# Infini attention's causal mask: from two TensorE matmuls into VectorE's fused add-and-maximum, with new due times for all steps

## The chip, the cores and the metric

One core of one Trainium2 chip runs the whole program. The metric is the device time of one execution in microseconds (us); smaller is better. The engines are TensorE (PE, with its weight load PEld), VectorE (DVE), ScalarE (ACT), GpSimd (POOL) and SyncE (SP, which here only issues DMAs). Each engine runs its own instruction list strictly in order; semaphores tie the lists together.

## The reference, cut to what matters

Six pre-norm residual layers act on x of 4 batches by 256 tokens by 128 channels, in float32: Infini attention, cross attention, a mixture of experts, geometric attention, a wide cross attention and a channel-mixing feed-forward. Only the first is touched by the change in its arithmetic:

```python
N_HEADS = 16; SEG = 64           # T = 256, so four segments; 8 channels a head
causal = jnp.triu(jnp.ones((SEG, SEG), dtype=bool), k=1)
def step(carry, qkv):            # lax.scan over the four segments
    M, z = carry; q, k, v = qkv
    sq = _sigma(q)
    A_mem = jnp.matmul(sq, M) / (jnp.sum(sq * z[:, :, None, :], -1, keepdims=True) + EPS)
    scores = jnp.matmul(q, jnp.swapaxes(k, -2, -1)) * inv_sqrt_dk
    scores = jnp.where(causal, -jnp.inf, scores)
    A_dot = jnp.matmul(jax.nn.softmax(scores, axis=-1), v)
    A_s = beta * A_mem + (1.0 - beta) * A_dot
    ...                          # M and z take in this segment's keys and values
```

## The kernel before, in words

A layer's work on one batch is a chunk: 6 layers by 4 batches, 24 chunks. A chunk is cut into steps (project, maxima0, maxima1, turn_max, exps1, exps0, values, normalise for each group of four heads; prepare, parts, merge, output, scale, to_columns once for each chunk). The table `WHEN` gives each step a due time within its layer; `schedule()` adds the chunk's start (4 for each batch, 16 for each attention layer) and the group number, and sorts. The one sorted list of 774 steps is the order in which every engine runs its share, so a due time moves a step on all engines at once. MOE runs within the spans of CROSS and GEO, FFN within and after WIDE. Engine shares meet in PSUM: "v" jobs are made by PE and taken by DVE, "a" jobs are made by PE and taken by ACT, each in four banks before WIDE; PE may write a bank only when the job four before it has been taken. This is how far PE can run ahead.

In Infini attention a group of four heads runs like this. project puts the queries and keys of the four heads into strips (PE, then ACT). maxima0 and maxima1 each take two heads: PE makes the scores of the four segments (a 128 by 128 block per head: two segments of rows, two of columns) and then adds the causal mask with one bfloat16 matmul per head, the identity times `masks16`; DVE takes the maximum of each row and segment with one tensor_reduce per head (two results per row). turn_max transposes the maxima (PE) and adds them to the query strips (DVE). exps1 and exps0 make the scores again, turned and with the maximum in them (PE), take the exponential (ACT) and cut what lies above the diagonal (POOL). values and normalise finish the group. Beside them run recall, remember and answer, once for each segment but the last: the memory of the scan. remember of a segment waits for DVE's recall of it, and recall and answer wait for DVE's remember.

parts (once per chunk) holds a chain: ACT copies the projections, DVE subtracts (`low_done`), ACT clips and exponentiates (two instructions), DVE makes `sigT` from that. keys_values makes keys and values for the WIDE layer ahead of time during INFINI and CROSS (PE, ACT, and an SP store); fetch reads them back in WIDE.

In geometric attention the mask already goes another way: `BARRED = (GEO,)` sends its maxima through `tensor_tensor_reduce`, which adds the mask to the scores in PSUM and takes the maximum in one pass, one instruction for each of the two row tiles (128 and 256 keys wide).

Of the kernel before, what the change touches and what calls it, by code (L numbers as in the profile page):

```python
# [8 lines left out]
F32R = mybir.dt.float32r  # L9
BF16 = mybir.dt.bfloat16  # L10
U32 = mybir.dt.uint32
# [4 lines left out]
P = 128  # L16
# [34 lines left out]
CONSTANTS = [("ident", 128), ("blocks", D + H), ("iota", 8), ("strip_one", 1)]  # L51
BARRED = (GEO,)
CUT = (INFINI, GEO)
# [16 lines left out]
class Tally:  # L70
# [5 lines left out]
    def next(self, name, by=1):  # L76
# [15 lines left out]
    CROSS: {  # L92
        "prepare": -2.563, "parts": -4.368, "project": -3.74, "maxima1": -3.301, "maxima0": -2.451,
        "turn_max": -2.038, "exps1": -1.411, "exps0": -1.213, "values": -0.309, "normalise": 0.288, "merge": 3.9,
        "output": 5.672, "scale": 6.036, "to_columns": 6.758,
    },
    MOE: {
        "prepare": 7.431, "turn_gates": 8.146, "block0": 8.636, "block1": 8.991, "block2": 9.551, "block3": 9.785,
        "block4": 10.216, "block5": 10.457, "output": 12.372, "scale": 12.974, "to_columns": 13.593,
    },  # L100
    GEO: {
        "compose": -12.479, "prepare": 0.415, "parts": -1.866, "project": -0.99, "maxima0": -0.379, "maxima1": 0.124,
        "turn_max": 0.746, "exps1": 1.52, "exps0": 1.733, "values": 2.648, "normalise": 3.009, "merge": 6.979,
        "output": 7.861, "scale": 8.277, "to_columns": 9.335,
    },
    WIDE: {
        "fetch": 0.232, "prepare": -44.13, "parts": -0.358, "project": 0.3, "maxima0": 1.597, "maxima1": 1.989,
        "exps0": 1.701, "exps1": 2.277, "shares0": 2.341, "shares1": 2.634, "turns0": 3.095, "turns1": 3.566,
        "values": 4.016, "output": 7.264, "output_part": 6.507, "output_later": 0.099, "scale": 7.775,
        "to_columns": 8.491,  # L110
    },
    FFN: {
        "channel": 11.567, "output": 19.407,
    },
# [124 lines left out]
def build(nc, x, ctx_in, tables, to_split, ctx_weights, constants, picks, rounded, kept, out):  # L239
# [29 lines left out]
    with ExitStack() as stack:  # L269
        def sb(name, shape, dt=F32):  # L270
            return stack.enter_context(nc.sbuf_tensor(name, shape, dt))
# [16 lines left out]
        def segment(s):  # L288

            return slice(s % 2 * SEG, s % 2 * SEG + SEG)  # L290
# [10 lines left out]

        ident16 = sb("ident16", [P, P], BF16)

        masks16 = sb("masks16", [P, 2, P], BF16)

        masks = sb("masks", [P, len(MASK_BLOCKS), P])
# [153 lines left out]
        dve_wrote = sem("dve_wrote")  # L460
        POOL_CONSTS, VECTOR_ONES, VECTOR_CONSTS = 10, 6, 15

# [46 lines left out]
        def _(pe):  # L509
# [173 lines left out]
            def maxima(seen, layer, u, c, g, i, t):  # L683
# [466 lines left out]
        def _(dve):  # L1150
# [16 lines left out]
            def make_constants():  # L1167
                dve.wait_ge(consts_loaded, 16)
                dve.tensor_copy(ident16[:], ident).then_inc(vector_consts, 1)
                dve.wait_ge(masks_loaded, 16)  # L1170
                rows = masks[:, MASK_BLOCKS.index("infini_rows"):MASK_BLOCKS.index("infini_rows") + 1, 0:SEG]
                dve.tensor_copy(masks16[:, 0, :].rearrange("p (t k) -> p t k", t=QT), rows.to_broadcast([P, QT, SEG])).then_inc(
                    vector_consts, 1)
                dve.tensor_copy(masks16[:, 1, :], masks[:, MASK_BLOCKS.index("geo_rows"), :]).then_inc(vector_consts, 1)
                dve.wait_ge(scratch_loaded, 16)
# [109 lines left out]
            def maxima(seen, layer, u, c, g, i, t):  # L1285
# [9 lines left out]
                for p in range(2):  # L1295
# [237 lines left out]
```

## Time and profile before

| | |
|---|---|
| median of 3 runs | 447.21 us (446.72 to 447.27) |
| the profiled execution's own time | 448.44 us |
| its span, first to last instruction | 446.7 us |
| mean granted TensorE clock | 0.992 of full |
| PE busy | 415.8 us, 93% |
| DVE busy | 341.0 us, 76% |
| ACT busy | 282.9 us, 63% |
| POOL busy | 159.8 us, 36% |

The stages of the span are, roughly: loading and start to 15 us, INFINI to 106 us (the chunks' `sigT` instructions start at 13.48, 37.48, 59.99 and 83.36), CROSS to about 196 with MOE joining at about 155, MOE and GEO to about 305, WIDE to 436, the last FFN steps to 445. A matmul's duration holds its way through the array, and neighbours overlap, so the distance from one start to the next is its price on PE. The same holds for DVE: an instruction's duration overlaps the next one's start.

### The profile page before, as it was taken

Reading aid. Unit: us, or ns where it says so; the run is one execution under the profiler, and the core shown is the slowest. Engines: PE = TensorE matmul, PEld = TensorE weight load, DVE = VectorE, ACT = ScalarE, POOL = GpSimd, SP = SyncE. Lnnn points to the kernel's source line nnn. Section 1 sums busy time; section 2 is a strip of 40 time slices with the busy share of each in tenths; the row PEclk is TensorE's granted clock in tenths of the full one; section 3 lists DMA queues with packets and bytes.
Section 4 is the critical chain, followed back from the end, with each engine's and each line's share of the span. In section 5 each row is a group of like instructions: output and inputs, shape, how many; then the busy total and the mean of one; then the engine's idle time right before and its main releaser. Section 6 shows DMA issues by size and latency. Waiting matters only on the chain.

```text
span 446.7 us, 11245 instructions
## 1 busy us (share of the span) xinstructions
PE 415.8 (93%) x4092; PEld 318.2 (71%) x4092; DVE 341.0 (76%) x1156; ACT 282.9 (63%) x755; POOL 159.8 (36%) x300
## 2 busy tenths in 40 slices
PE   4699999999999999998889999998999999999886
PEld 3477777777776767675767768766778778688665
DVE  5466878787988998988897899995874965864834
ACT  2347575756889876745343566776887696785822
POOL 3024555454200401001132224443764663554531
PEclk9999999999999999999996999999999999999999
DMA  7811111111112110160000000000022121121001
GB/s 220 351 50 51 49 48 51 48 48 49 49 48 85 58 49 2 48 237 1 1 1 1 1 1 3 1 3 0 22 77 95 48 94 48 49 94 50 1 1 47
DMA packets 10084, 24.39 MB, mean 55 GB/s; under 512 B 944, under 2 KB 4912, under 8 KB 9904
## 3 DMA queue, kind: packets, MB, share of 16 engines
q1 hardware_dynamic: 10032, 23.69, 14.7%
q8 instruction: 34, 0.56, 0.5%
q14 instruction: 18, 0.15, 0.1%
HBM read 14.77 MB, written 8.91 MB: 53 GB/s over the span
## 4 chain that ended last, share of the span: by engine, by line
PE 74%; DVE 18%; ACT 4%; issue 2%; POOL 0%; POOLq 0%; DVEq 0%; ACTq 0%
PE ps L534 62%; PE ps L537 12%; DVE ps L1302 3%; DVE xn L1201 2%; DVE max_strips L1306 2%; DVE wide_max L1290 1%; DVE combine L1262 1%; ACT pq L1020 1%; DVE hidden_a L1274 1%; DVE hidden_b L1278 1%; DVE max_strips L1302 1%; DVE sigT L1240 1%; DVE qk_low L1228 1%; DVE strips L1313 1%; ACT sig_e L970 1%
## 5 line engine op out<-in xcount | busy, mean ns | idle before, releaser
L534 PE MATMUL ps<-strips 32*64 32x64 f32 (+2 forms) x1152 | 68.8, 279 | 9.0 <-DVE max_strips L1302 3.2
L1097 POOL TENSOR_TENSOR pq<-pq,wide_shares 128x1024 f32<-128x1024 f32 x32 | 60.9, 1906 | 40.8 <-DVE wide_shares L1337 40.8
L534 PEld LDWEIGHTS ps<-strips 32*128 32x128 f32 (+1 forms) x1152 | 47.0, 164 | 33.9 <-issue 11.1
L1020 ACT ACTIVATE pq<-ps,wide_max 128x256 f32<-128x256 f32 x128 | 59.1, 482 | 15.5 <-DVE wide_max L1290 15.4
L1306 DVE TENSOR_REDUCE max_strips<-ps 128x2 f32<-128x128 f32 (+1 forms) x128 | 56.1, 484 | 14.5 <-PE ps L534 13.8
L1032 ACT ACTIVATE pt<-ps 128x256 f32<-128x256 f32 (+1 forms) x128 | 54.1, 492 | 18.7 <-PE ps L534 17.2
L1134 POOL TENSOR_SCALAR var_eps<-meanvar 128x2 f32<-128x2 f32 x24 | 5.3, 223 | 149.8 <-DVE meanvar L1193 149.8
L1290 DVE TENSOR_REDUCE wide_max<-ps 128x2 f32<-128x512 f32 x64 | 40.9, 681 | 10.7 <-PE ps L534 10.6
L1342 DVE COPY pt<-ps 128x512 f32<-128x512 f32 x48 | 31.7, 682 | 19.6 <-PE ps L537 19.3
L993 ACT ACTIVATE strips<-ps,consts 128x512 fp32r<-128x512 f32 x48 | 33.0, 688 | 15.8 <-PE ps L534 14.6
L1302 DVE CUSTOM_DVE_ANT_0 ps<-ps,masks 128x128 f32<-128x128 f32 (+1 forms) x128 | 41.5, 390 | 0.8 <-PE ps L534 0.8
L534 PE MATMUL ps<-pt,v_ones 128*32 128x128 f32 (+1 forms) x768 | 41.2, 332 | 0.1
L1105 POOL TENSOR_SCALAR_AFFINE_SELECT pt<-pt 128x256 f32<-128x256 f32 x64 | 24.8, 411 | 43.1 <-ACT pt L1032 43.1
L1115 POOL TENSOR_SCALAR_AFFINE_SELECT pt<-pt 128x256 f32<-128x256 f32 x64 | 24.8, 413 | 39.8 <-ACT pt L1029 39.8
L537 PE MATMUL ps<-consts,pq 128*128 128x128 f32 x256 | 34.8, 277 | 2.4 <-DVE pt L1342 2.4
L534 PE MATMUL ps<-xnT,table 128*128 128x256 f32 x120 | 33.7, 402 | 1.2 <-DVE hidden_b L1278 0.5
L537 PEld LDWEIGHTS ps<-consts,pq 128*128 128x128 f32 x256 | 28.0, 141 | 9.5 <-issue 5.7
L534 PE MATMUL ps<-kv,q 64*128 64x256 f32 x256 | 32.8, 391 | 1.6 <-ACT xnT L918 0.9
L534 PE MATMUL ps<-qk_high,strip_pick 128*128 128x256 f32 x96 | 30.5, 339 | 3.1 <-DVE sigT L1240 2.9
L534 PE MATMUL ps<-pt,kv 128*64 128x256 f32 x256 | 31.2, 385 | 0.8 <-issue 0.8
L1029 ACT ACTIVATE pt<-ps 128x384 f32<-128x384 f32 x64 | 27.9, 488 | 3.4 <-PE ps L534 3.4
L1038 ACT ACTIVATE raw<-ps 128x256 f32<-128x256 f32 x48 | 18.5, 386 | 17.6 <-PE ps L534 16.9
(159 smaller groups left out, 898.5 us busy)
## 6 DMA issues: line engine op xcount, KB each, us to landing
kept<-pq SPq DMA_DIRECT2D x16, 512.0 KB, 2.6
kv<-kept SPq DMA_DIRECT2D x16, 512.0 KB, 3.2
table<-in_table SPq DMA_DIRECT2D x1, 1412.0 KB, 10.8
wk_wv<-in_ctx_weights SPq DMA_DIRECT2D x2, 512.0 KB, 6.5
x<-in_x SPq DMA_DIRECT2D x4, 128.0 KB, 3.6
table<-in_table SPq DMA_DIRECT2D x1, 512.0 KB, 10.9
whole<-in_to_split SPq DMA_DIRECT2D x4, 128.0 KB, 9.9
out<-x SPq DMA_DIRECT2D x4, 128.0 KB, 1.8
```

The lines of the kernel that those rows point to most:

```text
L534: return pe.matmul(o, l, r, start=start, stop=stop)
L537: return pe.transpose(o, i, idn)
L993: act.activation(strips[i % 3][:].rearrange("p k s -> p (k s)"), o[:], ACT.Identity, bias=C("strip_one")).then_inc(psa_taken, 1)
L1020: last = act.activation(PQ[i % 2][:, j, tile, :], s_bank(n)[:, tile * S:(tile + 1) * S], ACT.Exp, bias=wide_max[i % 2][:, tile, j:j + 1], ...
L1029: act.activation(PT_geo[i % 2][:, j, :], o[:, 0:3 * P], ACT.Exp, scale=SCALE[layer]).then_inc(psa_taken, 1)
L1032: act.activation(pt[:, :, j, 0:w], o[:, 0:QT * w].rearrange("p (t q) -> p t q", t=QT), ACT.Exp, scale=SCALE[layer]).then_inc(psa_taken, 1)
L1097: pool.tensor_tensor(e, e, share[:, :, None].to_broadcast([P, 2 * QT, S]), ALU.mult).then_inc(shared, 1)
L1105: last = pool.affine_select(e, e, [[0, 2], [1, P]], ALU.is_ge, 0.0, 0, -1)
L1290: dve.tensor_reduce(wide_max[i % 2][:, :, 2 * t + h], s_bank(n)[:].rearrange("p (t k) -> p t k", t=QT), AX.X, ALU.max, negate=True).then_i ...
L1302: last = dve.tensor_tensor_reduce(row, row, barred(layer, w), -1.0, FAR, ALU.add, ALU.min, max_strips[i % 2][:, tile, at:at + 1])
L1306: last = dve.tensor_reduce(max_strips[i % 2][:, :, at], o[:, 0:QT * w].rearrange("p (n k) -> p n k", n=QT), AX.X, ALU.max, negate=True)
L1342: dve.tensor_copy(PT[i % 2][:, :, 2 * int(what[-1]) + h, :], o[:].rearrange("p (t q) -> p t q", t=QT)).then_inc(psv_taken, 1)
```

## The change

Infini's maxima join the fused path: `BARRED` takes INFINI in, PE's two mask matmuls of each maxima step are dropped (the last score matmul of each head now ends the accumulation and signals DVE), and DVE issues one `tensor_tensor_reduce` of 64 keys for each of the two segment columns of a head, four for each step where there were two tensor_reduce. The bfloat16 identity and masks and the three casts that make them at the start go.

```diff
-BARRED = (GEO,)
+BARRED = (INFINI, GEO)
...
     INFINI: {
-        "keys_values": -2.018, "keys_values_later": 1.994, "enter": -6.535, "ones": -59.307, "enter_scale": -6.09,
-        "enter_columns": -4.98, "constants": -5.278, "prepare": -4.659, "parts": -4.386, "recall": -3.21,
-        "project": -3.875, "remember": -2.496, "answer": -2.21, "maxima0": -3.408, "maxima1": -2.661,
-        "turn_max": -2.281, "exps1": -1.485, "exps0": -1.419, "values": -0.193, "normalise": 0.383, "merge": 4.136,
-        "output": 5.115, "scale": 5.899, "to_columns": 6.919,
+        "keys_values": -2.27092, "keys_values_later": 2.00586, "enter": -7.5273, "ones": -56.47753,
+        "enter_scale": -6.39015, "enter_columns": -5.23546, "constants": -5.44163, "prepare": -4.82313,
+        "parts": -4.4643, "recall": -3.36075, "project": -3.88614, "remember": -2.7822, "answer": -2.38623,
+        "maxima0": -2.8641, "maxima1": -2.59854, "turn_max": -2.10075, "exps1": -1.6959, "exps0": -1.65853,
+        "values": -0.38969, "normalise": 0.22213, "merge": 4.10067, "output": 4.45127, "scale": 5.25823,
+        "to_columns": 6.74614,
     },
...
     FFN: {
-        "channel": 11.567, "output": 19.407,
+        "channel": 15.27507, "output": 19.77244,
     },
...
-        POOL_CONSTS, VECTOR_ONES, VECTOR_CONSTS = 10, 6, 15
+        POOL_CONSTS, VECTOR_ONES, VECTOR_CONSTS = 10, 6, 12
...
-                            mm(banks[j][segment(s), at:at + SEG], qk[strip, 0, of].bitcast(F32), qk[strip, 1, of].bitcast(F32),
-                               start=s < 2, stop=False)
-                    for j in range(2):
-                        mm(banks[j][:, 0:QT * SEG], ident16[:], masks16[:, 0, :], start=False).then_inc(psv_ready, 1)
+                            last = mm(banks[j][segment(s), at:at + SEG], qk[strip, 0, of].bitcast(F32),
+                                      qk[strip, 1, of].bitcast(F32), start=s < 2, stop=s >= 2)
+                            if s == NSEG - 1:
+                                last.then_inc(psv_ready, 1)
...
-                dve.tensor_copy(ident16[:], ident).then_inc(vector_consts, 1)
-                dve.wait_ge(masks_loaded, 16)
...
-                        w = SEG if layer == INFINI else S
-                        last = dve.tensor_reduce(max_strips[i % 2][:, :, at], o[:, 0:QT * w].rearrange("p (n k) -> p n k", n=QT), AX.X,
+                        last = dve.tensor_reduce(max_strips[i % 2][:, :, at], o[:].rearrange("p (n k) -> p n k", n=QT), AX.X,
```

The due times of CROSS, MOE, GEO and WIDE change as well. Sorted out, the orders differ like this (g is the group of heads, s the segment; steps of the memory and of other chunks stand between):

| part | order before | order after |
|---|---|---|
| start | project 0, maxima0 0, recall, project 1, maxima1 0, enter of batch 1 | project 0, enter of batch 1, recall, project 1, maxima0 0, remember, maxima1 0 |
| INFINI, each group | project g+1, maxima1 g, normalise, remember s, exps1 and exps0 g-1, maxima0 g+1, turn_max g, answer, recall s+1, values | project g+1, maxima0 g, remember s, normalise, exps1 and exps0 g-1, maxima1 g, values, answer, recall s+1, turn_max g |
| CROSS, each group | maxima0 g, exps1 g-1, values g-2, maxima1 g+1, exps0 g-1, turn_max g, project, normalise g-2 | the same, with normalise g-3 |
| GEO, each group | maxima1 g, exps1 g-1, maxima0 g+1, values g-2, exps0 g-1, turn_max g | the same, with exps0 ahead of values |
| WIDE, each group | maxima0 g, shares1 g-1, exps0 g, maxima1 g, values g-2, turns0 g-1, exps1 g, project, shares0 g, turns1 g-1 | maxima0 g, shares1 g-1, turns0 g-1, exps0 g, maxima1 g, values g-2, project, exps1 g, shares0 g, turns1 g-1 |
| FFN | channel of batch 0 in WIDE's batch 2, of 1 in WIDE's batch 3, of 2 ahead of the last scale, of 3 after the last to_columns | channel of 0 in WIDE's batch 3, of 1 ahead of the last scale, of 2 and 3 after the last to_columns |

Most of MOE's steps come 0.2 to 0.5 due-time units earlier beside CROSS and GEO (its output 1.0), GEO's attention steps 0.2 to 0.7, and WIDE's 0.4 to 1.1.

## Rows read from the trace of the kernel before

**Rows 1.** Page, busy us, share of the span and instructions of each engine
```profile
PE 415.8 (93%) x4092; PEld 318.2 (71%) x4092; DVE 341.0 (76%) x1156; ACT 282.9 (63%) x755; POOL 159.8 (36%) x300
```

**Rows 2.** Page, chain of work that ended last, share by engine
```profile
PE 74%; DVE 18%; ACT 4%; issue 2%; POOL 0%; POOLq 0%; DVEq 0%; ACTq 0%
```

**Rows 3.** Windows: stretch, its length, busy us of PE, PEld, DVE, ACT, POOL, clock
```profile
13.48:37.48 24.00, 22.48 (x226) 17.09 (x227) 12.37 (x48) 10.14 (x24) 6.13 (x18) 1.00 0.38 149
37.48:59.99 22.51, 22.43 (x322) 16.94 (x321) 16.66 (x69) 14.88 (x38) 11.31 (x34) 1.00 0.12 49
59.99:83.36 23.37, 23.29 (x330) 17.74 (x329) 18.64 (x76) 15.15 (x39) 12.23 (x36) 1.00 0.12 47
83.36:106.50 23.14, 23.06 (x326) 17.15 (x324) 18.49 (x75) 13.75 (x34) 11.37 (x34) 1.00 0.12 48
106.50:155.00 48.50, 47.84 (x534) 35.16 (x534) 42.70 (x109) 41.54 (x89) 11.15 (x30) 1.00 0.17 66
196.00:250.00 54.00, 48.18 (x366) 37.47 (x367) 46.61 (x204) 24.09 (x58) 11.23 (x26) 0.94 0.06 22
310.00:340.00 30.00, 29.39 (x240) 22.47 (x239) 23.48 (x53) 25.89 (x97) 18.04 (x11) 1.00 0.16 54
```

**Rows 4.** Timeline, PE, one maxima step of INFINI: start, us, engine, line
```profile
65.43 0.46 PE L534 MATMUL ps<-strips 32*64 32x64 f32 x16
65.82 0.29 PE L534 MATMUL ps<-masks,ident 128*128 128x128 bf16 x2
65.94 0.39 PE L537 MATMUL ps<-consts,raw 128*128 128x128 f32 x2
```

**Rows 5.** Timeline, DVE, the maximum of that kind of step
```profile
72.57 0.49 DVE L1306 TENSOR_REDUCE max_strips<-ps 128x2 f32<-128x128 f32 x2 [0.20 <-PE ps L534]
72.98 0.20 DVE L1319 RECIPROCAL rec<-ps 128x8 f32<-128x8 f32 x1
```

**Rows 6.** Timeline, DVE, the fused instruction in GEO
```profile
263.97 0.33 DVE L1302 CUSTOM_DVE_ANT_0 ps<-ps,masks 128x128 f32<-128x128 f32 x1
264.22 0.47 DVE L1302 CUSTOM_DVE_ANT_0 ps<-ps,masks 128x256 f32<-128x256 f32 x1
264.60 0.42 DVE L1313 TENSOR_TENSOR strips<-ps,strips 128x256 fp32r<-128x256 f32 x1
```

**Rows 7.** Waits of DVE from 59.99 to 83.36: total us, times, longest
```profile
DVE qk_low L1228 <- ACT qk_high L956: 1.1, 1, 1.1
DVE sigT L1240 <- ACT sig_e L970: 0.8, 1, 0.8
DVE x L1371 <- PE ps L534: 0.7, 1, 0.7
DVE max_strips L1306 <- PE ps L534: 0.6, 2, 0.3
DVE rec L1319 <- PE ps L537: 0.3, 1, 0.3
```

**Rows 8.** Timeline, the first group of INFINI
```profile
4.19 0.47 SPq L473 DMA_DIRECT2D mixed<-in_ctx  x1
16.23 0.70 PE L534 MATMUL ps<-strips 32*64 32x64 f32 x16 [0.78 <-ACT strips L993]
16.86 0.39 PE L534 MATMUL ps<-masks,ident 128*128 128x128 bf16 x2
17.01 0.56 PE L534 MATMUL ps<-qk_high,strip_pick 128*128 128x256 f32 x1
18.97 0.64 PE L537 MATMUL ps<-consts,mixed 128*128 128x128 f32 x2
```

**Rows 9.** Timeline, PE, the tail
```profile
436.40 1.03 PE L534 MATMUL ps<-xnT,channel_weights 128*128 128x256 f32 x4
437.26 1.05 PE L534 MATMUL ps<-channel_weights,xnT 128*128 128x128 f32 x8
439.40 0.44 PE L537 MATMUL ps<-consts,xn 128*128 128x128 f32 x2 [1.08 <-DVE xn L1201]
```

**Rows 10.** Windows, one 5 us stretch in the MOE and GEO part
```profile
240.00:245.00 5.00, 4.41 (x22) 3.98 (x22) 3.27 (x17) 0.69 (x1) 0.00 (x0) 0.50 0.00 0
```

More of the change, by code:

```diff
@@ L9 @@
 F32R = mybir.dt.float32r
-BF16 = mybir.dt.bfloat16
 U32 = mybir.dt.uint32
@@ L91 @@
+        "enter_scale": -6.39015, "enter_columns": -5.23546, "constants": -5.44163, "prepare": -4.82313,
[3 more added lines that the diff above has]
+        "to_columns": 6.74614,
     },
     CROSS: {
-        "prepare": -2.563, "parts": -4.368, "project": -3.74, "maxima1": -3.301, "maxima0": -2.451,
@@ L94 @@
-        "turn_max": -2.038, "exps1": -1.411, "exps0": -1.213, "values": -0.309, "normalise": 0.288, "merge": 3.9,
-        "output": 5.672, "scale": 6.036, "to_columns": 6.758,
+        "prepare": -3.07442, "parts": -4.4223, "project": -3.96721, "maxima1": -3.59143, "maxima0": -2.80381,
+        "turn_max": -2.35376, "exps1": -1.72665, "exps0": -1.45715, "values": -0.63473, "normalise": 0.91529,
+        "merge": 5.27682, "output": 5.73185, "scale": 6.25414, "to_columns": 6.90524,
     },
     MOE: {
-        "prepare": 7.431, "turn_gates": 8.146, "block0": 8.636, "block1": 8.991, "block2": 9.551, "block3": 9.785,
@@ L99 @@
-        "block4": 10.216, "block5": 10.457, "output": 12.372, "scale": 12.974, "to_columns": 13.593,
+        "prepare": 7.04427, "turn_gates": 7.68737, "block0": 8.47908, "block1": 8.6674, "block2": 9.2157,
+        "block3": 9.2769, "block4": 10.30555, "block5": 10.35799, "output": 11.34248, "scale": 12.46668,
+        "to_columns": 13.106,
     },
     GEO: {
-        "compose": -12.479, "prepare": 0.415, "parts": -1.866, "project": -0.99, "maxima0": -0.379, "maxima1": 0.124,
-        "turn_max": 0.746, "exps1": 1.52, "exps0": 1.733, "values": 2.648, "normalise": 3.009, "merge": 6.979,
@@ L104 @@
-        "output": 7.861, "scale": 8.277, "to_columns": 9.335,
+        "compose": -15.46169, "prepare": 0.68142, "parts": -2.13027, "project": -1.25471, "maxima0": -1.03348,
+        "maxima1": -0.18606, "turn_max": 0.44421, "exps1": 0.92861, "exps0": 1.01009, "values": 2.36239,
+        "normalise": 2.77307, "merge": 6.61566, "output": 7.04106, "scale": 8.09392, "to_columns": 8.85367,
     },
     WIDE: {
-        "fetch": 0.232, "prepare": -44.13, "parts": -0.358, "project": 0.3, "maxima0": 1.597, "maxima1": 1.989,
@@ L108 @@
-        "exps0": 1.701, "exps1": 2.277, "shares0": 2.341, "shares1": 2.634, "turns0": 3.095, "turns1": 3.566,
-        "values": 4.016, "output": 7.264, "output_part": 6.507, "output_later": 0.099, "scale": 7.775,
-        "to_columns": 8.491,
+        "fetch": 0.60885, "prepare": -40.30091, "parts": -1.19653, "project": -0.70965, "maxima0": 0.71105,
+        "maxima1": 1.18009, "exps0": 1.12673, "exps1": 1.38508, "shares0": 1.46691, "shares1": 1.93528,
+        "turns0": 2.01584, "turns1": 2.6476, "values": 3.22609, "output": 7.09498, "output_part": 5.36302,
@@ L111 @@
+        "output_later": 0.36382, "scale": 7.29714, "to_columns": 7.98912,
     },
     FFN: {
-        "channel": 11.567, "output": 19.407,
+        "channel": 15.27507, "output": 19.77244,
     },
@@ L300, in build @@
         ident = C("ident")
-        ident16 = sb("ident16", [P, P], BF16)
-        masks16 = sb("masks16", [P, 2, P], BF16)
         masks = sb("masks", [P, len(MASK_BLOCKS), P])
@@ L1168, in make_constants @@
                 dve.wait_ge(consts_loaded, 16)
-                dve.tensor_copy(ident16[:], ident).then_inc(vector_consts, 1)
-                dve.wait_ge(masks_loaded, 16)
[L1171 to L1174, printed above, removed]
                 dve.wait_ge(scratch_loaded, 16)
```

## The prediction

> **What bounds the kernel now.** I read the totals first: PE is busy for 93% of the span and DVE for 76% [rows 1]. The chain that ended last says the same: 74% of it is PE and 18% DVE [rows 2]. An average hides that stages differ, so next come the windows. In the three full INFINI chunks PE is idle for 0.08 us of each 22.5 to 23.4 us, while DVE works 16.7 to 18.6 us: PE alone sets the pace there [rows 3]. CROSS is close to that (47.8 of 48.5 us, DVE 42.7), WIDE too (29.4 of 30). Where MOE and GEO run together both are short of work in turn: PE 48.2 of 54 us, DVE 46.6, at a mean clock of 0.94 [rows 3], with one stretch at a granted clock of 0.50, the lower level of 1.2 GHz [rows 10].
>
> So taking work from PE in INFINI shortens the path as long as DVE, which is given more, stays behind PE. That is the question of this change: the reader should look for DVE's reserve in these chunks, not for its mean.
>
> **Part 1: PE's mask matmuls.** A maxima step runs 16 score records, then two mask matmuls that start at 65.82; the next operation starts at 65.94 [rows 4]. The pair costs 0.12 us of PE's time, although each lasts 0.2 us and more by its own row. There are 4 chunks x 4 groups x 2 = 32 such steps: 3.8 us, 0.96 us a chunk. In the first group the pair takes 0.15 us (16.86 to 17.01) [rows 8], so the first chunk gives about 1.1. It can't be below nothing: PE issues two instructions fewer in each step, and nobody else needs them.
>
> **Part 2: DVE's maxima.** Now two reduces start at 72.57 and the next work at 72.98: 0.41 us a step [rows 5]. The new form has no row at 64 keys; the nearest are GEO's at 128 and 256. The first takes 0.25 us from start to start (263.97 to 264.22), the second 0.38 (264.22 to 264.60) [rows 6], the accumulator's read-out within. That is 0.13 us for 128 keys more, so 64 keys come to 0.185 us, and a step with four of them to 0.74. The extra is 0.33 a step, 2.6 a chunk, 10.6 in all. Bounds: no dearer than the 128-key row (1.0 a step, extra 0.59, 4.7 a chunk), no cheaper than that line's value at no keys, 0.12 (0.48 a step, extra 0.07, 0.6 a chunk). I take 0.185: 64 keys lie nearer to the 128-key row than to an empty instruction.
>
> The Trainium skill ("VectorE: DVE Perf Modes", section on the TRN2 errata) speaks against this part: each instruction pays its fixed latency, so many small tiles pay it many times, and it gives 120 cycles plus one per element at 0.96 GHz for a PSUM source. An estimate from that page is 0.26 us for the old reduce and 0.19 for a new one: 0.77 a step against 0.52, an extra of 0.25 where the rows give 0.33. The rows agree on the fixed part and have the old reduce cheaper, at 0.205; the sum by the page would be 8.0 us of extra DVE work instead of 10.6.
>
> **What lies on the path.** I take the chunk from 59.99 to 83.36. DVE is busy 18.6 of 23.4 us; of the 4.7 idle, 3.5 are waits for others [rows 7] and 1.2 lie between its own instructions. Of the waits one stays whatever the order: 0.8 ahead of `sigT`, for ACT's two passes after `low_done`. The others, for PE's maxima, output, turned rows and for ACT's copy of fresh projections, shrink when DVE comes later. So DVE needs at least busy + 1.2 + 0.8 + 2.6. With the busy times of rows 3 that is 21.3, 23.2 and 23.1 us for the three chunks. PE needs its busy time less 0.96: 21.5, 22.3, 22.1. The larger of each: 21.5 + 23.2 + 23.1 = 67.8, against 69.0 now. DVE takes PE's place in two chunks of three, and of 2.9 us that PE gives up there 1.2 are left. Two engines this close, tied by four banks, don't run without stops: the new order puts recall, turn_max, project and maxima0 only ahead of remember, which waits for DVE's recall. I add 0.3 us a chunk, an estimate between nothing and the 0.8 of the one fixed wait. These three chunks: -0.3 us.
>
> **Part 3: the first group.** PE stands 0.78 us for the strips ahead of the first scores [rows 8]. In the new order the transposes of batch 1 (enter) and project 1 lie between, so that wait is filled. Its context block was asked for at 4.19 us [rows 8], long before, so enter brings no new wait on SP's queue. DVE works 12.4 of 24 us in this chunk [rows 3] and hides its extra. First chunk: -0.8 - 1.1 = -1.9 us. The three casts that go lie ahead of a chain through ACT and `sigT` that ends later; they bring nothing, and leave nothing uncovered.
>
> **Part 4: the other moves.** In CROSS and GEO the order in a group is the old one with one neighbour swapped or a normalise later. In WIDE turns0 moves ahead of maxima1 on every engine; its input is multiplied by POOL a group earlier in both orders, and PE is full there [rows 3]. SP's list holds only stores and fetches, all stores first in both orders, so nothing on it is passed. POOL's list keeps the cuts in pairs; the earlier enter puts one short norm step ahead of them. MOE's steps come a little earlier beside GEO; DVE sets much of that stretch, with the same work as before. I take nothing for all this, with bounds of 3 us to either side, about half of PE's idle time from 196 to 250 [rows 3]. Whether the slow stretch comes again is part of that: 4.41 busy us at 0.50 [rows 10] would be 2.2 at full clock.
>
> **Part 5: the tail.** A channel step takes PE 1.9 us (436.40 to 437.26 + 1.05) [rows 9]. Channel 1 leaves WIDE's last batch, where PE is full: -1.9. It takes the place of channel 2 in the gap behind the last output, whose end still shows a wait of 1.08 [rows 9]. Channel 2 now runs after the last transposes, ahead of channel 3: +1.9. Together nothing; bounds 1.9 to either side, if only one half of it counts.
>
> **The sum.** -1.9 - 0.3 + 0 + 0 = -2.2 us. The profiled execution took 448.4 us, of which 446.7 are span; the runs' median is 447.2, 1.2 below. From its own time the sum gives 446.2, from the median 445.0, which I predict.
>
> **The rivals.** *DVE's waits survive (slower).* In-order waits need not shrink: if the new order places each DVE wait as badly as the old one, the 2.7 us that I let vanish stay in each chunk, 3 x 2.7 = 8.1 less the 0.9 allowed: +7.2, 452.2. It decides from about 1.3 us a chunk of surviving waits (3.9, less what the start and the chunks gain, is a little above now). For it: `sigT` and `qk_low` hang on ACT, and remember comes closer to recall. Against it: the new order puts maxima1 ahead of parts and of output, the places of the two longest waits that can shrink.
>
> *PE's saving in full (faster).* If the fused instruction costs its lower bound, DVE stays under PE: 65.9 for the three chunks, -3.1. With the start's 1.9, and 2.2 if the slow stretch doesn't come, 440.0. For it: DVE has 4.7 us idle in the heaviest chunk. Against it: the price at 64 keys would have to be far off the line through two rows.
>
> *The change does nothing.* The new order loses in MOE and GEO what the start wins: 447. For it: DVE is the fuller engine there in many stretches and PE's gain in INFINI ends before it.
>
> **How the numbers follow.** Forecast 445.0: 0.34. Surviving waits, 449 to 452: 0.28. PE's saving, 440 to 443: 0.20. Nothing, 446.5 to 448: 0.18. The forecast's own range, with the price bounds and half the bounds of parts 4 and 5, is 443 to 447. To leave out no more than 2 in 10 the range goes from 440.5 to 451.5. A measurement of this kernel tells about 0.2%, 0.9 us, from no change. Faster: 0.20 and most of the forecast, 0.51. Same: 0.18 and the forecast's upper edge, 0.19. Slower: 0.30.
>
> **What would show it.** In the profile after: fused instructions with 64 keys in INFINI, start to start about 0.185 us, 128 of them; no bfloat16 matmul; DVE busy up by about 10 us and PE's chunks with idle time of 0.5 to 1.5 us that waits for DVE. The first scores start at about the same time without the 0.78 ahead of them, and `sigT` of the second chunk comes about 1.9 us earlier. If the later `sigT` distances grow beyond 23.4 us, the first rival holds; if they fall to 22.3, the second. I am wrong altogether if the difference arises after 155 us.

## The result, and the profile after

| | before | after |
|---|---|---|
| median of the runs, us | 446.89 (446.72 to 447.27) | 442.61 (442.22 to 444.35) |
| ratio | 1 | 0.9906 (0.989 to 0.9921) |
| profiled execution, us | 448.44 | 442.61 |
| its span, us | 446.7 | 440.9 |

The change wins 4.3 us where 2.2 were forecast. The two profiled spans differ by 5.8: before's profiled execution lay 1.2 above the median on which the prediction stood, and it holds the stretch at half clock of [rows 10].

The totals and the chain's shares (the page of after), against [rows 1, 2]:

```profile
PE 412.9 (94%) x4028; PEld 311.1 (71%) x4028; DVE 346.8 (79%) x1345; ACT 280.9 (64%) x755; POOL 159.3 (36%) x300
...
PE 72%; DVE 18%; ACT 4%; issue 2%; POOL 1%; DMA 1%; SPq 0%; POOLq 0%; DVEq 0%; ACTq 0%
```

PE has lost 64 instructions (the mask matmuls) and is still the chain. The new DVE instruction, by line and shape (busy us, mean ns):

```profile
L1293 DVE CUSTOM_DVE_ANT_0 ps<-ps,masks 128x64 f32<-128x64 f32 x128 | 24.7, 254 | 4.6 <-PE ps L531 4.3
```

and one step of it on DVE's timeline (start, us):

```profile
60.48 0.22 DVE L1293 CUSTOM_DVE_ANT_0 ps<-ps,masks 128x64 f32<-128x64 f32 x1
60.61 0.14 DVE L1293 DVE_READ_ACCUMULATOR2_ANT max_strips<- 128x1 f32 x1
60.61 0.27 DVE L1293 CUSTOM_DVE_ANT_0 ps<-ps,masks 128x64 f32<-128x64 f32 x1
...
60.80 0.27 DVE L1293 CUSTOM_DVE_ANT_0 ps<-ps,masks 128x64 f32<-128x64 f32 x1
...
60.98 0.27 DVE L1293 CUSTOM_DVE_ANT_0 ps<-ps,masks 128x64 f32<-128x64 f32 x1
...
61.16 0.41 DVE L1361 TENSOR_TENSOR x<-x,ps 128x256 f32<-128x256 f32 x1
```

From start to start 0.13, 0.19, 0.18 and 0.18: 0.68 a step where 0.74 was forecast, an extra of 0.27 over the 0.41 of [rows 5], 8.6 us in all.

The windows of after from one `sigT` to the next, against the first three of [rows 3] (columns as there):

```profile
13.36:34.78 21.42, 20.49 (x195) 16.27 (x196) 13.37 (x81) 10.09 (x24) 6.13 (x18) 0.76 0.42 165
34.78:56.79 22.01, 21.68 (x305) 15.93 (x304) 19.48 (x117) 14.72 (x38) 11.37 (x34) 1.00 0.13 51
56.79:79.77 22.98, 22.64 (x315) 17.39 (x314) 20.59 (x125) 15.18 (x39) 12.16 (x36) 1.00 0.13 48
```

The chunks last 21.42, 22.01 and 22.98 against 24.00, 22.51 and 23.37. The prediction had the first at 22.1 (1.9 less) and the next two at 21.8 and 23.5 (its floors of 21.5 and 23.2, each with the 0.3 that it allowed; its third floor, 23.1, belongs to the chunk after these). The fourth `sigT` starts 3.6 us earlier than before. But at the first X update of CROSS (148.68 before, 149.75 after) nothing of that is left. The gain that reaches the end arises from there on, above all where MOE and GEO run together. Three windows of after there (from CROSS's last `parts` to GEO's third):

```profile
161.12:202.59 41.47, 40.99 (x348) 30.32 (x347) 37.78 (x108) 26.66 (x56) 3.00 (x6) 1.00 0.24 90
202.59:227.18 24.59, 21.00 (x156) 15.96 (x156) 23.53 (x106) 9.54 (x23) 5.45 (x13) 1.00 0.01 1
227.18:253.60 26.42, 24.70 (x237) 19.46 (x236) 25.05 (x120) 14.65 (x36) 8.09 (x20) 1.00 0.01 2
```

and the same three of before:

```profile
160.25:205.24 44.99, 43.82 (x361) 32.36 (x359) 39.13 (x114) 28.02 (x58) 5.02 (x10) 1.00 0.22 84
205.24:231.02 25.78, 21.18 (x151) 16.44 (x150) 23.25 (x103) 9.42 (x22) 4.45 (x10) 1.00 0.00 1
231.02:261.13 30.11, 27.73 (x231) 22.15 (x230) 24.98 (x118) 14.53 (x35) 7.13 (x18) 0.89 0.01 1
```

92.5 us against 100.9, with nearly the same count of instructions on PE and DVE. Part of it is work that now lies ahead of the anchor (PE works 58.4 us between CROSS's first and last `parts` after, 55.0 before), so the experiments, not this difference, say what each order is worth. Who waits there, by DVE's waits from 160 to 261 before:

```profile
DVE x L1371 <- PE ps L534: 5.3, 3, 2.6
DVE hidden_a L1274 <- ACT gate_tanh L1006: 2.2, 7, 0.6
```

and from 161 to 254 after:

```profile
DVE hidden_a L1265 <- ACT gate_tanh L1003: 1.0, 2, 0.8
...
DVE x L1361 <- PE ps L531: 0.4, 1, 0.4
```

The longest of those waits in place. Before, DVE's timeline around MOE's X update of the third batch:

```profile
243.22 0.41 DVE L1210 TENSOR_TENSOR combineT<-ps,combineT 8x256 fp32r<-8x256 f32 x1
246.28 0.42 DVE L1371 TENSOR_TENSOR x<-x,ps 128x256 f32<-128x256 f32 x1 [2.65 <-PE ps L534]
```

while PE makes the product it waits for:

```profile
241.86 4.38 PE L534 MATMUL ps<-table,wide_mixed 128*128 128x128 f32 x24
```

After, the same update stands behind GEO's maxima and the choice of experts on DVE:

```profile
234.55 0.14 DVE L1293 DVE_READ_ACCUMULATOR2_ANT max_strips<- 128x1 f32 x1
234.55 0.17 DVE L1237 COPY logits<-ps 128x16 f32<-128x16 f32 x1
...
236.84 0.41 DVE L1361 TENSOR_TENSOR x<-x,ps 128x256 f32<-128x256 f32 x1
```

and PE's product runs beside that:

```profile
233.84 2.92 PE L531 MATMUL ps<-table,wide_mixed 128*128 128x128 f32 x24
```

Over the three windows DVE works 87.4 of 100.9 us before and 86.4 of 92.5 after: its idle time falls from 13.5 to 6.1 us, and 4.9 of that is the wait at X updates. PE's busy time falls too, from 92.7 to 86.7. The product took 4.38 us in a stretch of which most had the granted clock of 0.50 of [rows 10] (the level of 1.2 GHz), and 2.92 at 1.00, so by that difference some 1.5 of the 2.65 us are the slower product.

### The profile page after: what moved, and what is told of

It is laid out like the page before. It is cut to its first block, busy times and chain, and to the rows that moved or that the text cites. A ratio compares the mean times of both kernels' runs of the same rounds, so it can differ in the third digit from the quotient of the medians.

```text
span 440.9 us, 11306 instructions
## 1 busy us (share of the span) xinstructions
PE 412.9 (94%) x4028; PEld 311.1 (71%) x4028; DVE 346.8 (79%) x1345; ACT 280.9 (64%) x755; POOL 159.3 (36%) x300
## 4 chain that ended last, share of the span: by engine, by line
PE 72%; DVE 18%; ACT 4%; issue 2%; POOL 1%; DMA 1%; SPq 0%; POOLq 0%; DVEq 0%; ACTq 0%
PE ps L531 59%; PE ps L534 13%; DVE ps L1293 5%; DVE max_strips L1293 1%; DVE hidden_a L1265 1%; DVE xn L1192 1%; ACT pt L1029 1%; DVE wide_max L1281 1%; POOL pq L1094 1%; DMA pt<-in_picks 1%; DVE hidden_b L1269 1%; DVE stats L1181 1%; DVE sigT L1231 1%; DVE strips L1303 1%; ACT sig_e L967 1%
## 5 line engine op out<-in xcount | busy, mean ns | idle before, releaser
L531 PE MATMUL ps<-strips 32*64 32x64 f32 (+2 forms) x1152 | 65.3, 275 | 6.7 <-DVE max_strips L1293 1.7
L1293 DVE CUSTOM_DVE_ANT_0 ps<-ps,masks 128x64 f32<-128x64 f32 (+2 forms) x256 | 66.0, 323 | 4.6 <-PE ps L531 4.3
L531 PEld LDWEIGHTS ps<-strips 32*128 32x128 f32 (+1 forms) x1152 | 46.0, 162 | 29.3 <-issue 10.4
L1296 DVE TENSOR_REDUCE max_strips<-ps 128x2 f32<-128x512 f32 x64 | 41.0, 686 | 4.3 <-PE ps L531 4.2
L531 PE MATMUL ps<-kv,q 64*128 64x256 f32 x256 | 36.3, 402 | 0.7 <-ACT raw L1035 0.7
L1293 DVE DVE_READ_ACCUMULATOR2_ANT max_strips<- 128x1 f32 x256 | 36.0, 141 | 0.0
L1026 ACT ACTIVATE pt<-ps 128x384 f32<-128x384 f32 x64 | 26.6, 494 | 5.0 <-PE ps L531 4.4
```

What stands on the lines that cost most here:

```text
L531: return pe.matmul(o, l, r, start=start, stop=stop)
L1026: act.activation(PT_geo[i % 2][:, j, :], o[:, 0:3 * P], ACT.Exp, scale=SCALE[layer]).then_inc(psa_taken, 1)
L1293: last = dve.tensor_tensor_reduce(row, row, barred(layer, w), -1.0, FAR, ALU.add, ALU.min, max_strips[i % 2][:, tile, at:at + 1])
L1296: last = dve.tensor_reduce(max_strips[i % 2][:, :, at], o[:].rearrange("p (n k) -> p n k", n=QT), AX.X, ALU.max, negate=True)
```

## The experiments

Old and new due times are the entries of `WHEN`, layer by layer, as the diff of the change has them; the short diffs here show one or two lines of the layers that were swapped. Ratios are to the kernel before, run on the same chip, with 95% intervals; 0.001 is 0.45 us. A ratio can differ from the quotient of the two medians, by 0.003 at most (e3, where three of ten executions took 454 to 455 us and seven 449 to 450).

**Arithmetic and order apart.** First the changed kernel with every due time of all six layers as before:

```diff
 WHEN = {
...
-        "maxima0": -2.8641, "maxima1": -2.59854,
+        "maxima0": -3.408, "maxima1": -2.661,
```

> The changed arithmetic (fused maxima, no mask matmuls) with every due time of the kernel before. Theory I (the new order earns the gain, the arithmetic alone little, as DVE's waits in INFINI stay where they were): 445.5 to 447.5, and the distances from one sigT to the next stay above 22.5 us. Theory II (the arithmetic earns it through PE's 3.8 us): 443 to 444, with distances of about 21.5, 22.3 and a first chunk 1 us shorter.

Measured 449.09, ratio 1.0036 (1.0023 to 1.0049): slower by 1.6 us, above both forecasts; the distances from `sigT` to `sigT` stay above 22.5, as theory I said. Then the kernel before, mask matmuls and all, with every new due time:

```diff
 WHEN = {
...
-        "maxima0": -3.408, "maxima1": -2.661,
+        "maxima0": -2.8641, "maxima1": -2.59854,
```

> The old arithmetic (mask matmuls, two-result reduce) with every new due time. Theory I: the order keeps most of the gain, 443 to 445 (PE's 3.8 us are lost, DVE gets 10 us of work less). Theory II: 446 to 448.

Measured 444.29, ratio 0.9927 (0.9904 to 0.995), as theory I said. The order alone brings 3.3 of the 4.2 us.

**Which layer's order.** The changed kernel with CROSS and all later layers at their old times, so that INFINI's alone are new:

```diff
     CROSS: {
-        "prepare": -3.07442, "parts": -4.4223,
+        "prepare": -2.563, "parts": -4.368,
...
```

> The changed arithmetic with the new due times of INFINI alone; CROSS, MOE, GEO, WIDE and FFN as before. If INFINI's part carries the gain (its milestones come 3.6 us earlier at the fourth sigT): 443 to 443.5. If the gain of INFINI is eaten in CROSS and what stays comes from the new order beside GEO: 446 to 447.

Measured 449.55, ratio 1.0086 (1.005 to 1.0122), slower than both forecasts.

The reverse, with INFINI's times old and all others new:

```diff
     INFINI: {
...
-        "maxima0": -2.8641, "maxima1": -2.59854,
+        "maxima0": -3.408, "maxima1": -2.661,
...
```

> The changed arithmetic; INFINI's due times as before, those of CROSS, MOE, GEO, WIDE and FFN new. Theory III (INFINI's new order is worth nothing, as with the old remainder, where it gave 449.6 against 449.1; the gain of the change comes from the other layers' order): 442 to 443. Theory IV (INFINI's new order is what lets DVE carry the fused maxima, its gain only passed on by the new remainder): 445 or more.

Measured 449.65, ratio 1.0051 (1.0032 to 1.0069), theory IV's range. And that order with the mask matmuls, from the kernel before:

```diff
     CROSS: {
-        "prepare": -2.563, "parts": -4.368,
+        "prepare": -3.07442, "parts": -4.4223,
...
```

> The kernel before with its mask matmuls and INFINI's old due times, the other layers' due times new. Theory III: the fused arithmetic cost 2 us with the old order, so without it 440 to 441, faster than the changed kernel. Theory IV: 444 to 445, as with all due times new.

Measured 450.49, ratio 1.0058 (1.0036 to 1.0081), slower than both forecasts. No half of the order gains by itself: e6 loses 2.6 us to the kernel before. The other two hold the fused arithmetic as well, which alone costs 1.6 us (e1); against e1 INFINI's half adds 0.5 us by the medians (2.2 by the ratios) and the rest 0.6, too little to tell. The place shows in the starts of the X updates (us, less those of before):

| X update of | after | INFINI new alone | all but INFINI new | the same with mask matmuls |
|---|---|---|---|---|
| INFINI, first batch | -3.90 | -4.15 | -1.92 | +0.16 |
| INFINI, fourth | -2.32 | -3.19 | +3.98 | +6.68 |
| CROSS, first | +1.07 | +1.01 | +6.03 | +8.72 |
| CROSS, fourth | -1.11 | +2.79 | +5.96 | +7.58 |
| GEO, third | -8.37 | +0.70 | -1.31 | +0.31 |
| WIDE, fourth | -7.07 | +0.71 | -0.01 | +1.58 |

With INFINI new alone the gain of 3 us is gone one chunk later. With the rest new and INFINI old, 5 to 7 us are lost, against the kernels with all times new (after, and e2), where INFINI and CROSS overlap, and only then 7 are won in MOE and GEO. In this kernel steps of the next layer run between those of the last one; that due times of two layers fit, or don't, together is how I read this, and no run tests it step by step.

Three layers at the other end, put back in the changed kernel: FFN alone; MOE and GEO; WIDE and FFN.

```diff
     FFN: {
-        "channel": 15.27507, "output": 19.77244,
+        "channel": 11.567, "output": 19.407,
     },
```

> The changed kernel with FFN's old due times, so channel 1 runs in WIDE's last batch and channel 2 in the gap behind the last output. By the prediction's part 5 the two positions cost the same: 442.6 within 0.5. If the later channel only lengthens the tail (the changed kernel's last output comes 7.1 us earlier, its end 5.8): 441.3.

Measured 444.59, ratio 0.9946 (0.9927 to 0.9964): 1.8 us of the gain go, where 0 or a small gain was expected.

```diff
     MOE: {
...
-        "block4": 10.30555, "block5": 10.35799, "output": 11.34248,
+        "block4": 10.216, "block5": 10.457, "output": 12.372,
...
     GEO: {
-        "merge": 6.61566, "output": 7.04106, "scale": 8.09392,
+        "merge": 6.979, "output": 7.861, "scale": 8.277,
```

> The changed kernel with MOE's and GEO's old due times. Theory III in its narrower form (the gain comes where MOE and GEO run together, 8 us between the milestones at 161 and 254 us in the profiles): 447 to 450. If the gain is rather WIDE's and FFN's: 443 to 444.

Measured 455.35, ratio 1.0169 (1.0144 to 1.0193), more than theory III's 447 to 450.

```diff
     WIDE: {
-        "fetch": 0.60885, "prepare": -40.30091, "parts": -1.19653,
+        "fetch": 0.232, "prepare": -44.13, "parts": -0.358,
...
     FFN: {
-        "channel": 15.27507, "output": 19.77244,
+        "channel": 11.567, "output": 19.407,
```

> The changed kernel with WIDE's and FFN's old due times. If MOE and GEO carry the gain: 442.6 to 443.5. If WIDE and FFN carry it (the old FFN times alone cost 2 us, together with the new WIDE times): 445 or more.

Measured 443.71, ratio 0.9915 (0.9895 to 0.9935): with WIDE old too the loss is within the noise. So MOE and GEO hold the largest piece, and e7 loses more than there was to win. It also sets old MOE times behind new CROSS times, a likely reason that was not tested apart.

**MOE and GEO in the old surroundings.** These two avoid that: the kernel before, mask matmuls and all, with new times of MOE and GEO alone, then from MOE on:

```diff
     MOE: {
-        "prepare": 7.431, "turn_gates": 8.146,
+        "prepare": 7.04427, "turn_gates": 7.68737,
...
     GEO: {
-        "merge": 6.979, "output": 7.861, "scale": 8.277,
+        "merge": 6.61566, "output": 7.04106, "scale": 8.09392,
```

> The kernel before (mask matmuls and all) with the new due times of MOE and GEO alone; INFINI, CROSS, WIDE and FFN as before. In all kernels run so far with new CROSS, MOE and GEO times CROSS's last to GEO's third `parts` took 92.4 to 94.6 us, with all three old 100.3 to 100.9. Theory VI: the gain belongs to MOE and GEO alone, 93 us here too, and what follows costs 1 to 2 us at the meeting with the old WIDE times: 440 to 443, faster than the changed kernel's 442.6. Rival (joint): it needs CROSS's new times ahead of it, as INFINI's old times did not fit CROSS's new ones; then 100 us or more, and 447 to 455.

Measured 445.25, ratio 0.9947 (0.9927 to 0.9967).

```diff
     MOE: {
-        "prepare": 7.431, "turn_gates": 8.146,
+        "prepare": 7.04427, "turn_gates": 7.68737,
...
     FFN: {
-        "channel": 11.567, "output": 19.407,
+        "channel": 15.27507, "output": 19.77244,
```

> The kernel before with the new due times from MOE on (MOE, GEO, WIDE, FFN); INFINI and CROSS and the arithmetic as before. INFINI and CROSS took 146.8 us before and 147.8 after from the first `sigT` to CROSS's last `parts`, so their old times lose nothing. Theory VI: 93 us between CROSS's last and GEO's third `parts` and the new tail: 438 to 441, faster than both kernels. Rival (joint): the meeting of old CROSS and new MOE costs 5 us or more, as that of old INFINI and new CROSS did: 446 to 452.

Measured 444.78, ratio 0.9942 (0.9921 to 0.9962). Faster than before, but neither falls into the range of theory VI: CROSS's last to GEO's third `parts` take 97.8 us (e11) and 97.7 (e12), not 93. Of the 5.3 us that after has less, 3.4 can be PE's work that new CROSS times move ahead of the anchor. DVE's waits from 160 to 258 with MOE and GEO new:

```profile
DVE hidden_a L1275 <- ACT gate_tanh L1007: 3.6, 6, 1.1
...
DVE x L1372 <- PE ps L535: 0.3, 1, 0.3
```

The wait at the X update has gone from 5.3 to 0.3 us, while the wait for `gate_tanh` grew from 2.2 to 3.6.

The granted clock has a part in these stretches, too. In every profile but those of after, e2 and e16 it falls to 0.50 for some microseconds between 205 and 256 us. e4 has after's order up to GEO's third `parts`, and in its profile the clock falls twice there:

```profile
160.28:255.04 94.76, 89.66 (x735) 68.03 (x734) 86.83 (x332) 50.84 (x114) 16.54 (x38) 0.96 0.11 40
213.00:218.00 5.00, 5.00 (x20) 4.16 (x20) 4.19 (x17) 1.12 (x4) 0.00 (x0) 0.66 0.00 2
227.00:231.00 4.00, 4.00 (x16) 3.00 (x16) 3.77 (x16) 1.67 (x5) 2.80 (x7) 0.57 0.01 4
```

That takes 94.76 us against after's 92.48, with 0.4 us of waiting at the X update in both. So one order alone can differ by 2.3 us here, and part of the 100.9 before (a clock of 0.89 in its third window) may be the clock. It is not the wait: e1 and e3, with MOE's and GEO's old times and the lowered clock for half as long as before, still wait 5.3 us at X updates and take 100.3 and 100.6.

**The one step.** MOE's `output` alone put back in the changed kernel, then MOE's times as a whole:

```diff
-        "output": 11.34248, "scale": 12.46668,
+        "output": 12.372, "scale": 12.46668,
```

> The changed kernel with one number put back: MOE's `output` is due at 12.372 as before instead of 11.34248; all other times are new. Theory V: the 6 to 8 us that the new orders win between CROSS's last and GEO's third `parts` come from this one step, asked for about a unit earlier, since DVE, in order, no longer stands for PE's product ahead of MOE's X update (5.3 us of such waits in the old order, 0.4 in the new). Put back, the time rises to 446 to 450 and DVE waits again 4 us or more at the X update of MOE. Rival: the gain is spread over many steps of MOE and GEO; this one alone costs at most 1 us, 442.6 to 443.6, and DVE's wait stays below 2 us.

Measured 464.22, ratio 1.036 (1.0324 to 1.0396), above theory V's 446 to 450. DVE's waits from 160 to 272:

```profile
DVE x L1361 <- PE ps L531: 9.3, 4, 3.5
DVE xn L1192 <- POOL rstd L1133: 2.9, 3, 1.2
```

> The changed kernel with MOE's due times as before, GEO's new. With both layers' old times the loss was 12.7 us in the profile. Theory V (MOE's steps carry the gain): most of it returns, 450 to 455, arising between 161 and 255 us. Rival (GEO's maxima and normalise, up to 0.8 units earlier, carry it): 443 to 446.

Measured 457.12, ratio 1.0239 (1.0203 to 1.0275), again above theory V's range. In e9 one number costs over 20 us against the changed kernel, five times the whole gain. The wait came back as theory V said, and the size overshot: `output` then stands 0.09 units ahead of `scale`, so DVE also waits for the norm between them (`rstd`). Three more kernels, all from the kernel before, take the step by smaller amounts. First MOE and GEO new, but the output later than in e11:

```diff
     MOE: {
...
-        "output": 11.34248, "scale": 12.46668,
+        "output": 11.9, "scale": 12.46668,
```

> The kernel before with the new times of MOE and GEO, as in the run that took 445.25 us, but with MOE's `output` due at 11.9, 0.57 units ahead of `scale` as in the old times (0.60), instead of 11.34 (1.12 ahead). Theory VII: the distance of the output from its neighbours carries the gain; VectorE's waits at the X update of MOE come back (0.3 us in that run, 5.3 in the old order) to 3 us or more and the time is 446.5 to 452. Rival: the other MOE and GEO times carry it; waits at the X update stay below 1.5 us and the time between 444.5 and 446.

Measured 457.48, ratio 1.024 (1.0214 to 1.0266): the waits of theory VII, and more than its time. DVE's waits from 160 to 268, and two windows:

```profile
DVE x L1372 <- PE ps L535: 7.9, 3, 2.9
```

```profile
215.00:220.00 5.00, 3.82 (x18) 3.29 (x19) 3.82 (x19) 0.69 (x1) 0.00 (x0) 0.50 0.00 0
245.00:250.00 5.00, 3.35 (x16) 2.71 (x17) 3.77 (x18) 0.86 (x2) 0.00 (x0) 0.53 0.00 0
```

The kernel before with the output alone earlier:

```diff
     MOE: {
...
-        "output": 12.372,
+        "output": 12.0,
```

> The kernel before with one number changed: MOE's `output` due at 12.0 instead of 12.372 (11.34 alone would write a norm's result before its last reader is done). Theory VII: a third of the way, 0.5 to 2.5 us less, 445 to 446.5, and the waits at MOE's X update fall below 4 us from 5.3. Rival: no change, 447 to 448, or slower, as the output then asks for PE before its blocks are through.

Measured 446.48, ratio 0.9989 (0.9971 to 1.0007), no difference that can be told, though the wait at the X update falls from 5.3 to 2.3 us. From 160 to 261 one wait gives way to the next:

```profile
DVE hidden_a L1274 <- ACT gate_tanh L1006: 4.1, 11, 0.9
DVE x L1371 <- PE ps L534: 2.3, 2, 1.8
```

And with GEO alone new:

```diff
     GEO: {
...
-        "merge": 6.979, "output": 7.861, "scale": 8.277,
+        "merge": 6.61566, "output": 7.04106, "scale": 8.09392,
```

> The kernel before with GEO's new times alone, MOE's as before. Rival of theory VII (GEO's steps, up to 0.8 units earlier, carry the gain): 445 to 446. Theory VII (MOE's output carries it): 447 to 452, with waits at MOE's X update of 4 us or more.

Measured 454.15, ratio 1.0155 (1.0134 to 1.0175), slower than both forecasts, with a waiting time at the X update of 7.0 us from 160 to 266. So neither the output alone, moved a third of the way (no change), nor GEO alone (+6.9 us) carries the gain; MOE's new times without GEO's were not run. MOE's and GEO's new times win 2.4 us together, and of their steps the place of MOE's `output` is a condition: 0.56 units later, 12 us are lost (e13, 457.48, against e11, 445.25), with DVE waiting 7.9 us for PE and PE at a granted clock of 0.50 and 0.53 in two stretches where it is busy for 3.8 and 3.4 of 5 us. How the loss divides between the waits and the clock is not shown. Whether another single step is as sharp was not tried.

**What DVE's new work costs.** The changed kernel and order, INFINI's maxima by the plain reduce of before and without any mask (the cut after the exponentials stays, so a row's subtracted maximum can lie too high, which the division takes out):

```diff
-                    if layer in BARRED:
+                    if layer == GEO:
...
-                        last = dve.tensor_reduce(max_strips[i % 2][:, :, at], o[:].rearrange("p (n k) -> p n k", n=QT), AX.X,
+                        last = dve.tensor_reduce(max_strips[i % 2][:, :, at], o[:, 0:QT * (SEG if layer == INFINI else S)].rearrange("p (n k) -> p n k", n=QT), AX.X,
```

> The changed kernel and order, but INFINI's maxima are one plain reduce over two segments for each job, as before: the causal mask is left out of the maxima, and VectorE has 10 us less to do in INFINI. My forecast took VectorE as the bound of the second and third full chunk (23.2 and 23.1 us against 22.3 and 22.1 for PE). Theory VIII: so it is in part: 440 to 441.5, distances of sigT 21.4 to 21.7 and 22.1 to 22.5 instead of 22.0 and 23.0. Rival: VectorE's added work is wholly hidden in the new order: 442 to 443, distances within 0.1 us of the changed kernel's.

Measured 440.16, ratio 0.9847 (0.9826 to 0.9868), 2.4 us below the changed kernel: theory VIII's time, but the distances, 21.90 and 22.83, are nearly the rival's. It is the fastest kernel of the study, for data whose masked scores don't stand far above the others. The same in the old order, the edit of e1 added:

> The old order and the old plain reduce for INFINI's maxima, without mask matmuls: the causal mask is left out of the maxima (the cut after the exponentials stays). So PE loses its 64 mask matmuls and VectorE gets nothing more. With the mask added by VectorE in the old order the time was 1.6 us above the kernel before; in the new order VectorE's share cost 2.4 us. Theory IX: PE's saving counts in full whatever the order, since PE sets INFINI's pace: 3 to 4.3 us, 442.7 to 444, and VectorE's added work costs 5 us or more in the old order, twice what it costs in the new one. Rival: in the old order in-order waits eat half of PE's saving as well: 445 to 446.5.

Measured 445.76, ratio 0.9967 (0.9954 to 0.998): the rival of theory IX. DVE's added work (e17 to e1) costs 3.1 us here, not 5. The second and third chunk in four kernels. New order, mask matmuls:

```profile
34.41:57.23 22.82, 22.66 (x322) 17.08 (x321) 17.46 (x69) 14.82 (x38) 11.30 (x34) 1.00 0.13 49
57.23:80.93 23.70, 23.38 (x330) 17.84 (x329) 19.53 (x76) 15.19 (x39) 12.11 (x36) 1.00 0.12 47
```

New order, plain maxima:

```profile
32.96:54.86 21.90, 21.64 (x306) 16.29 (x305) 17.21 (x68) 14.68 (x38) 11.22 (x34) 1.00 0.13 51
54.86:77.69 22.83, 22.38 (x314) 17.08 (x313) 18.96 (x76) 15.07 (x39) 12.10 (x36) 1.00 0.13 48
```

Old order, fused:

```profile
36.84:59.56 22.72, 22.33 (x306) 16.40 (x305) 18.68 (x116) 14.90 (x38) 11.26 (x34) 1.00 0.13 49
59.56:83.56 24.00, 23.09 (x314) 17.06 (x313) 20.83 (x124) 15.16 (x39) 12.20 (x36) 1.00 0.12 46
```

Old order, plain maxima:

```profile
35.88:57.94 22.06, 21.91 (x306) 16.48 (x305) 16.85 (x69) 14.88 (x38) 11.26 (x34) 1.00 0.13 51
57.94:80.90 22.96, 22.69 (x314) 17.14 (x313) 18.64 (x76) 15.15 (x39) 12.18 (x36) 1.00 0.12 48
```

The last INFINI chunk, from the fourth `sigT` to CROSS's first `parts`, in after and with plain maxima in the same order:

```profile
79.77:100.31 20.54, 19.53 (x296) 14.34 (x295) 18.90 (x115) 12.31 (x32) 10.32 (x31) 1.00 0.14 53
77.69:98.22 20.53, 19.54 (x296) 14.37 (x295) 16.57 (x68) 12.31 (x32) 10.28 (x31) 1.00 0.14 53
```

In the new order the mask matmuls are worth 0.92 and 0.87 us a chunk, and DVE's new work costs 0.11 and 0.15 (22.01 and 22.98 after), and 0.01 in the last. In the old order the matmuls are worth only 0.45 and 0.41 (against [rows 3]), and DVE's work costs 0.66 and 1.04. In these chunks, this is what the reordering does for the fused instruction; by whole runs DVE's added work costs 2.4 us in the new order and 3.1 in the old, no difference that can be told. Of the 2.4 us between e16 and the changed kernel the profiles show 1.9 in the first chunk (19.49 against 21.42); but in the profiles of seven kernels whose fused instruction and INFINI times are the changed kernel's, itself among them, that chunk took from 19.87 to 21.42. The nearest to e16 is e8, whose first `qk_low` row takes 0.28 us at 14.44 like e16's (after: 0.42 at 14.38): 19.87, 0.4 us above e16. So I put DVE's work in the first chunk at about 0.4 us, an estimate from this pair, and some 0.7 us in INFINI; where the rest of the 2.4 arises is not settled.

## Why the prediction was wrong

The ladder from the kernel before to the changed one, each kernel against the last: MOE and GEO new -2.4 us (e11), WIDE and FFN -0.2 (e12), INFINI's and CROSS's order -0.7 (e2), the arithmetic -0.9 (after). The last three are within their intervals of 1.2 to 1.4 us; together INFINI, CROSS and the arithmetic (e12 to after) are 1.6, within 1.1. It is the worth of each step in this sequence; other sequences give others (e7). The profiles of e2 and after differ by 1.9 from INFINI's third X update to the end.

**Part 4 failed, in its size.** "I take nothing for all this, with bounds of 3 us to either side": the moves of MOE and GEO are worth 2.4 us, inside the bounds and more than half of the gain. The prediction saw that "DVE sets much of that stretch, with the same work as before" and took the same work for the same time. DVE's busy time there is indeed the same (87.4 and 86.4 us); what changed is its idle time, 13.5 and 6.1 us, of which 4.9 are how long it stands in order behind an operation of PE that another place of the step hides. That this wait is what makes the 2.4 us is argued, not shown: e11 sheds 5.0 us of it and gains 2.4, e14 sheds 3.0 and gains nothing that can be told, and the granted clock differs between these profiles. It had [rows 3] with PE 48.2 and DVE 46.6 of 54 us, each short of work in turn, and didn't ask for the waits of that stretch: 5.3 us at one kind of step, the X update. The sentence "I am wrong altogether if the difference arises after 155 us" names the case that came.

**Part 1 held.** 0.96 us a chunk forecast, 0.92 and 0.87 measured, where the order lets it through.

**Part 2 held in kind.** 0.185 us forecast for an instruction, 0.18 measured, the first of a step 0.13; the extra is 8.6 us, not 10.6, as the first of each step is cheaper. DVE's busy time is 346.8 with the fused form and 338.1 with the plain one in the same order, 8.7 more. The Trainium skill's section on the TRN2 errata ("VectorE: DVE Perf Modes") led to an estimate of 8.0, nearer than the line through two rows, but by errors that cancel: 0.77 and 0.52 us a step where 0.68 and 0.41 were measured. Its estimate of 0.26 for the old reduce is not borne out, at 0.205 from start to start.

**What lies on the path missed by its method, not by much in its sum.** "DVE takes PE's place in two chunks of three" is refuted: in those two, the chunks behind the third and the fourth `sigT`, DVE's whole extra work costs 0.15 and 0.01 us where the floors had 0.9 and 1.0. Without that work the first of them still takes 22.83 us, 0.5 above its PE floor of 22.3. The floors counted 2.0 us of DVE's idle time as staying (1.2 and 0.8); in the second and third chunk of after 2.5 and 2.4 were left. INFINI's gain by its own anchors was larger than forecast (3.6 us at the fourth `sigT`, where the prediction's terms give 2.5), and CROSS gave it back; between CROSS's first and last `parts` PE has 3.4 us more to do than before. Measured by the ladder, INFINI, CROSS and the arithmetic give 1.6 us of the 2.2. That the sum is near is chance, as its terms were not.

**Part 3 held as to the wait.** The 0.78 us of [rows 8] are filled. Its 1.9 us can't be read off: the first chunk's length moves by 1.5 us between executions. It took 19.87 to 21.42 us in the seven profiles named above, and 22.70 to 24.15 in seven with the mask matmuls and INFINI's old times, so it fell by more than 1.2 us.

**Part 5 held as a sum.** WIDE and FFN together bring 0.2 us, within the noise. The changed kernel with FFN's old times alone is 1.8 us slower (e4), just inside the part's bound of 1.9, so its zero counts only with WIDE's new times beside it. In the tail one more channel step runs before the last transposes:

```profile
428.88 1.03 PE L531 MATMUL ps<-xnT,channel_weights 128*128 128x256 f32 x4
...
432.10 0.44 PE L534 MATMUL ps<-consts,xn 128*128 128x128 f32 x2 [0.85 <-DVE xn L1192]
```

The wait of 1.08 in [rows 9] is 0.85 now, and the tail from the last X update on grew from 10.6 to 11.8 us, as what left WIDE came in here.

**The rivals.** Surviving waits: the fused form in the old order shows them, at 3.1 us (e17 to e1) and not 7.2; the new order takes most of them away in the chunks' profiles (0.26 us against 1.70 in the second and third), while the runs (2.4 us) don't show it. PE's saving in full: the measured 442.6 lies in that rival's range of 440 to 443, but its condition, the instruction at its lower bound of 0.12 us, didn't come (0.17 on average). Its third term did, as after's profile shows no slow stretch in MOE and GEO. That 440.0 is close to the 440.16 without DVE's extra work is chance, for 2.4 us of the latter come from MOE and GEO. The signs set for the rivals, later `sigT` distances beyond 23.4 or down to 22.3, did not come either: 22.01 and 22.98.

## What to carry to other kernels

Where two layers run together and neither engine is full, list the waits of that stretch before forecasting that moves bring nothing: an in-order engine with the same busy time shed nearly 5 us of waits at one kind of step. Shedding a wait is not yet time won, though: with 3 us of it gone, e14 was no faster. Due times of overlapping stages are one object: a part of one order in the surroundings of the other mostly lost, by up to 16 us to the kernel before, so a step is judged only with its neighbours moved along. Anchors in such a schedule pass work to each other; only an offset that stays constant to the end is a gain.

## What the runs showed of the hardware

The matmul rows of the start are slow while the clock's column says full speed. Before (PE's timeline; the window from 15 to 18 us has a granted clock of 1.00):

```profile
17.80 0.41 PE L534 MATMUL ps<-qk_low,strip_pick 128*128 128x256 f32 x1
...
26.88 0.28 PE L534 MATMUL ps<-qk_low,strip_pick 128*128 128x256 f32 x1
```

and after, where the column says 0.50 in that window:

```profile
16.10 0.41 PE L531 MATMUL ps<-qk_low,strip_pick 128*128 128x256 f32 x1
```

The same record takes 0.41 us in both, and 0.28 later. Before, PE had stood 0.78 us at 16 us [rows 8] and the rows are fast by 26.6; with all new times and mask matmuls PE works on without that gap and they are fast by 23.6, in the changed kernel's profile at about 24.4. So the rows' own durations, not the column, say how fast PE runs there.
